# Issuing the stores of the attended rows from ScalarE's queue instead of GpSimd's

## The diff under test

The store of each output moves from GpSimd's program to ScalarE's. ScalarE issues the store of output e-1 after it has issued the high part of output e, and the last store of a tile after a wait for the last low part. On GpSimd the expansion for the next tile's first group stays at the end of the tile. Sizes, addresses, buffers and semaphores are the same.

```diff
 def values_scalar(nc, act, io, m, s):
+    def store(t, e):
+        ri, ec = divmod(e, C)
+        act.wait_ge(s.at_lo, t * 8 + (e + 1))
+        both = io.a_scr[ri].rearrange("b n c p t -> p (b n) c t")[:, :, ec, bass.ts(t, P)]
+        act.dma_start(both, m.raw[:, e % 2, :].rearrange("p (a r) -> p a r", r=P)).then_inc(s.at_stored[e % 2], 16)
...
                 act.wait_ge(s.at_stored[e % 2], t * 64 + 16 * (e // 2))
             nc.scalar.activation(stage(m, e)[0].bitcast(F32R), m.stat[:, 2 + e % 2, :], ACT.Identity,
                                  bias=m.bo[:, e:e + 1]).then_inc(s.at_hi, 1)
+            if e:
+                store(t, e - 1)
+        store(t, 2 * C - 1)
...
 def values_pool(nc, pool, io, m, s):
...
         for g in range(1, GROUPS):
             expand(nc, nc.gpsimd, pool, m, s, t, g, 1)
-        for e in range(2 * C):
-            if e == 0 and more:
-                expand(nc, nc.gpsimd, pool, m, s, t + 1, 0, 1)
-            ri, ec = divmod(e, C)
-            pool.wait_ge(s.at_lo, t * 8 + (e + 1))
-            both = io.a_scr[ri].rearrange("b n c p t -> p (b n) c t")[:, :, ec, bass.ts(t, P)]
-            pool.dma_start(both, m.raw[:, e % 2, :].rearrange("p (a r) -> p a r", r=P)).then_inc(s.at_stored[e % 2], 16)
+        if more:
+            expand(nc, nc.gpsimd, pool, m, s, t + 1, 0, 1)
```

## What the kernel has to compute

```python
out_r = jnp.einsum('bhnm,bhmd->bhnd', w, vr).transpose(0, 2, 1, 3).reshape(Bsz, N, D)   # w: softmax weights
out_i = jnp.einsum('bhnm,bhmd->bhnd', w, vi).transpose(0, 2, 1, 3).reshape(Bsz, N, D)   # N = 4, D = 512
attn_r = out_r @ Wo_r.T + bo_r
attn_i = out_i @ Wo_i.T + bo_i
R = jnp.einsum('bnd,ned->bne', attn_r, int_Wr) - jnp.einsum('bnd,ned->bne', attn_i, int_Wi)
```

## Where the time went without the edit

| what | before |
|---|---|
| median of 3 runs | 3387.3 us (3386.88 to 3389.95) |
| span of the profiled execution | 3381.2 us |
| TensorE busy | 3041.9 us (90%) |
| VectorE busy | 1728.3 us (51%) |
| ScalarE busy | 1131.4 us (33%) |
| GpSimd busy | 527.8 us (16%) |
| mean granted TensorE clock | 0.952 of full speed |

### Profiler output for the unedited kernel

How to read it: one execution, slowest core, us unless ns; L and a number is a source line. 1 busy time by engine, 2 the same in 40 slices (tenths; PEclk the granted TensorE clock), 3 DMA queues, 4 the chain that set the end, 5 groups by cost and what they waited for, 6 DMA issues and landing times. The chain is left out here.

```text
span 3381.2 us, 38365 instructions
## 1 busy us (share of the span) xinstructions
PE 3041.9 (90%) x14288; PEld 2464.6 (73%) x14288; DVE 1728.3 (51%) x2106; ACT 1131.4 (33%) x1491; POOL 527.8 (16%) x483
## 2 busy tenths in 40 slices
PE   6999999999999999998999997999987988876366
PEld 4878788888878788886888886777776866664245
DVE  3246343332336353431666567445543279998943
ACT  2235323422225223421222223223322245454522
POOL 4000010010000010011000001222221046654410
PEclk9999999999999999998999998999998998888678
DMA  4223244443323244455131404554453564552100
GB/s 134 93 87 100 87 149 136 157 165 127 99 85 100 90 138 142 146 172 165 51 100 50 112 1 138 151 139 107 118 157 98 192 215 158 171 183 94 38 32 7
DMA packets 252054, 396.06 MB, mean 117 GB/s; under 512 B 16146, under 2 KB 180274, under 8 KB 251940
## 3 DMA queue, kind: packets, MB, share of 16 engines
q1 hardware_dynamic: 219792, 285.78, 27.8%
q0 software_dynamic: 31856, 108.58, 9.5%
q10 hardware_dynamic: 292, 0.16, 0.0%
HBM read 306.90 MB, written 87.56 MB: 117 GB/s over the span
## 5 line engine op out<-in xcount | busy, mean ns | idle before, releaser
L161 DVE TENSOR_TENSOR ws<-raw,ws 128x1024 fp32r<-128x1024 f32 x272 | 322.3, 1222 | 794.0 <-ACT ws L156 793.6
L156 ACT CAST ws<-raw 128x1024 fp32r<-128x1024 f32 x272 | 273.3, 1047 | 872.0 <-PE acc L391 824.6
L389 PE MATMUL acc<-x,ws 128*128 128x512 f32 x1152 | 456.8, 397 | 32.6 <-DVE ws L161 32.6
L390 PE MATMUL acc<-x,ws 128*128 128x512 f32 x1152 | 455.7, 396 | 0.0
L391 PE MATMUL acc<-x,ws 128*128 128x512 f32 x1152 | 455.6, 395 | 0.0
L389 PE MATMUL acc<-h,ws 128*128 128x512 f32 x1024 | 405.4, 396 | 0.0
L390 PE MATMUL acc<-h,ws 128*128 128x512 f32 x1024 | 404.6, 395 | 0.0
L391 PE MATMUL acc<-h,ws 128*128 128x512 f32 x1024 | 404.6, 395 | 0.0
L389 PE MATMUL acc<-h,x 128*128 128x512 f32 x656 | 272.0, 415 | 97.3 <-DVE h L1497 29.9
L455 POOL DMA_DIRECT2D s_scr<-tmp x128 | 69.3, 541 | 1361.3 <-DVE tmp L350 1354.9
L389 PEld LDWEIGHTS acc<-x,ws 128*128 128x128 f32 x1152 | 216.3, 188 | 85.8 <-issue 33.1
(11 more groups left out here) (207 smaller groups left out, 5315.2 us busy)
## 6 DMA issues: line engine op xcount, KB each, us to landing
raw<-in_w_units SPq DMA_DIRECT2D x272, 512.0 KB, 3.9
h<-s_scr SPq DMA_DIRECT2D x256, 256.0 KB, 5.2
s_scr<-tmp POOLq DMA_DIRECT2D x128, 256.0 KB, 4.1
a_scr<-raw POOLq DMA_DIRECT2D x64, 512.0 KB, 4.9
h<-a_scr SPq DMA_DIRECT2D x64, 512.0 KB, 6.2
raw<-in_late_units SPq DMA_DIRECT2D x57, 512.0 KB, 4.6
ri_scr<-stage POOLq DMA_DIRECT2D x32, 512.0 KB, 3.7
ri<-ri_scr POOLq DMA_DIRECT2D x16, 1024.0 KB, 6.8
```

What stands on the lines that cost most here:

```text
L156: nc.scalar.copy(dst[0], m.raw[:, k, :]).then_inc(s.hi_done, 1)
L161: nc.vector.tensor_tensor(dst[1], m.raw[:, k, :], dst[0].bitcast(F32), ALU.subtract).then_inc(s.lo_done, 1)
L389: nc.tensor.matmul(out, stationary[0], moving[0], start=start, stop=False)
L390: nc.tensor.matmul(out, stationary[0], moving[1], start=False, stop=False)
```

## Measured

Slower: a run takes 1.0% more time than it did.

| what | before | after |
|---|---|---|
| median | 3387.1 us (4 runs) | 3421.5 us (4 runs) |
| span of the profiled execution (its time after: 3427.1 us) | 3381.2 us | 3425.4 us |
| first to last output of the eight projections | 474.3 us | 512.6 us |
| GpSimd busy | 527.8 us | 469.8 us |
| ScalarE busy | 1131.4 us | 1130.9 us |

The kernel became slower, by a ratio of 1.0102 (95% interval 1.0088 to 1.0117), 34.4 us between the medians. The time from the first to the last output is read from the starts of ScalarE's output instructions (2126.32 and 2600.66 us before, 2131.34 and 2643.94 us after). It grew by 38.3 us, so the loss lies in this stage. The two profiled spans differ by more than the medians, 44.2 us: the execution profiled after is the slowest of its four, and 5.0 us of the difference lie ahead of the first output, where neither kernel has issued one of these stores yet.

What follows compares the result with a forecast made beforehand. The prediction took the store's round trip to bound each tile's projection. A later first store (1.2 us), three longer periods (3.9 us) and a next-tile delay (about 1 us) made 6 us per tile, 48 us: 3435 us, range 3398 to 3475.

Steps and rivals of the forecast that it cites:

- 48 us of loss: Whole kernel: stores running one at a time cost 6 us in each of eight tiles, plus some at the end.
- What bounds the stretch: Projection ending each tile: the store's round trip bounds it, as eight outputs share two landing halves; ScalarE waited 48 times of 64.
- Two stores overlapped before, and now they run one at a time: Projection stores: store e-1 now cannot start until store e-2 has landed; before, two overlapped at 3.49 us per output.
- The lone store lands in 4.3 us: Projection store on ScalarE's hardware queue: estimated landing 4.3 us with no partner in flight, against 4.9 us for GpSimd's.
- The landing of 2.7 us: Strongest way to not slower: lone 512 KB store lands in about 2.7 us, period 3.2 us; faster 0.10, within 0.2% 0.06.
- The period is 4.8 us: Projection outputs: period about 4.8 us, 1.3 us above 3.49 us; three periods up to output 5 cost 3.9 us.
- A few tenths: Projection period: a few tenths of a us on top of one full landing, for the output instruction and the issue.
- The first store of a tile starts 1.2 us later: Start of each tile's projection stores: the first store starts about 1.2 us later than before.
- The loss is 6 us per tile: Each of eight tiles: later first store, longer periods and a delayed next tile, partly covered by TensorE, lose 6 us.
- the cover that the prediction named: End of each tile: TensorE's last two projections and next values partly cover the rest of the loss; no separate size.
- ScalarE's wait for the last low part: End of each tile: ScalarE's wait before the last store delays the next tile by about 1 us.

## Review

### Why the prediction was right

It forecast 48 us of loss from one mechanism; 34.4 us were measured. The mechanism is shown; its size came out in part by luck. By point:

- *What bounds the stretch.* Right. The projection's outputs wait for stores to free two landing halves, and TensorE waits behind them. With a third half and nothing else changed, the changed kernel went from 3421.5 us to 3364.6 us.
- *Two stores overlapped before, and now they run one at a time.* Right, and this is the main cause of the measured loss. In the changed kernel each output follows the issue of the store ahead of it by one whole landing, 4.4 to 4.5 us per output in a tile without loads beside it, where the kernel before took about 3.5 us. TensorE's wait behind these outputs rose from 27.4 to 60.2 us. Both halves of the proof stand: with the stores on ScalarE's queue but issued right behind their own outputs the kernel took 3378.8 us, below the 3390.6 us of the kernel before measured beside it; with the stores left on GpSimd and only held back until the next output it took 3497.9 us. The queue is not the cause: each against the kernel before as measured beside it (3387.1 us for the change, 3390.6 us for the other two), ScalarE's queue gains 11.8 us in the early order, and in the late order it loses 34.4 us where GpSimd's loses 107.3 us. So the late order costs 46 us on the one queue (34.4 + 11.8) and 107 us on the other.
- *The lone store lands in 4.3 us.* Right: the median is 4.3 us in a tile without loads and 4.4 us over all 64 stores, the smallest 4.1 us. The landing of 2.7 us, with which the prediction allowed for no loss, did not occur.
- *The period is 4.8 us, 1.3 us more than before, so three periods up to output 5 cost 3.9 us.* The sum came out, but by luck. Without loads beside it the period is 4.4 to 4.5 us, 0.3 to 0.4 us shorter than forecast. A few tenths had been added for the output instruction and the issue behind it. In the trace the issue starts within 0.16 us of the output instruction's start, while that instruction's 0.69 us are still running, so almost nothing comes on top of the landing. In the six tiles with loads, on the other hand, output 3 now follows output 2 by 6.0 us on average, where it took 3.85 us: the store of output 1 now starts only behind output 2 and lands amid the loads, a contention that the prediction had left out. Over all eight tiles the three intervals from output 2 to output 5 grew by 2.0, 0.4 and 1.5 us, 3.9 us together.
- *The first store of a tile starts 1.2 us later.* True of the two tiles without loads (1.0 and 1.2 us); in the six others it starts 0.7 us later. Output 2 came 0.8 us later on average.
- *The loss is 6 us per tile, with TensorE's next work covering what falls on the last two outputs.* Measured from the first output of a tile to the first of the next, a tile grew by 4.8 us on average (449.99 to 483.32 us over seven tiles), and the last tile's outputs by 4.9 us. From the first to the last output of a tile it is 6.4 us on average (220.8 to 271.9 us over eight), 1.7 us of it on outputs 6 and 7. But 1.8 us come back ahead of the next tile: TensorE ends a tile's last projection 4.5 us before ScalarE writes that output, where it was 2.4 us before, and is by then at work on the next tile's values. This is the cover that the prediction named.
- *ScalarE's wait for the last low part delays the next tile by about 1 us.* Not borne out on TensorE: from 2118 us on it waited 0.5 us in all for the value parts that ScalarE and VectorE write next. Without this term and with the smaller one for the first store, the forecast's own sum is 0.8 + 3.9 us, close to the 4.8 us measured per tile.

The Trainium skill's page "DMA: Bandwidth & Descriptors" says in its section "Issuing engine by pattern" that the hardware path from the sync and scalar engines is generally faster than GpSimd's. The runs agree for like orders, by 11.8 us in the early order and 73 us in the late one (107.3 - 34.4; part of this is that GpSimd's late issue starts 0.98 us after the output's start, ScalarE's 0.02 us), and show that an order on the faster path can lose more than the path gains.

### What to carry to other kernels

Moving a DMA to another engine's queue moves it into that engine's program order. Before doing so, write down what the instruction ahead of the issue waits for: if that is an earlier transfer out of the same small ring of buffers, transfers that overlapped become a chain, and the period becomes a whole landing (here 4.4 us instead of about 3.5 us, and 6.0 us where other loads run beside it). Either issue as early as the data is ready, or give the ring one buffer more; here the extra buffer was worth 60 us to the changed kernel (from 34.4 us slower than before to 26.0 us faster).

### What the hardware showed unexpectedly

By packets and bytes, the same store leaves GpSimd's queue in packets of 4,096 bytes and ScalarE's in packets of 512 bytes, the length of a row in the destination: 9,216 against 66,560 packets, 1,024 of each beyond what these sizes make of 33.6 MB. The size classes of the two pages agree: after the change there are 65,536 more packets of 512 B to 2 KB and 8,192 fewer of 2 to 8 KB. Yet the packets took about the same share of the 16 engines' span, 3.5 points less on the one (9.5 to 6.0%) and 3.6% on the other. ScalarE was held by an issue for 0.38 us, GpSimd for 0.89 us. And the first store of a tile, which starts amid the next tile's loads, kept its long round trip on either queue: output 2 followed output 1 by 7.6 to 8.1 us before and by 8.0 to 9.6 us after in the six tiles with such loads, against 4.0 and 4.3 to 4.5 us without them.
